# Recommendation model (DLRM): another order of the opening, nine tiles' last-table rows by SyncE

### Which function is being tuned?

```python
x = relu(dense_x @ bot_w0.T + bot_b0)          # 13 -> 512
x = relu(x @ bot_w1.T + bot_b1)                # -> 256
x = relu(x @ bot_w2.T + bot_b2)                # -> 128
ly = vmap(lambda W, idx: W[idx])(emb_W, lS_i)  # 26 tables, 2048 indices each
T = concatenate([x[:, None, :], transpose(ly, (1, 0, 2))], axis=1)
Z = einsum('bid,bjd->bij', T, T)
R = concatenate([x, Z[:, LI, LJ]], axis=1)     # 128 + 351
z = relu(R @ top_w0.T + top_b0)                # -> 1024
z = relu(z @ top_w1.T + top_b1)                # -> 1024
p = sigmoid(z @ top_w2.T + top_b2)
```

### What does the change do?

Dense samples come in pieces of 512, 512 and 1024 columns in place of two of 1024, and `bot_w0` is loaded by ScalarE's queue. The dots of tile 0 stand before and within the last round of the bottom network. `w_top1` is laid out by chunks, its splits are spread otherwise over the first phase, and the second top layer of tile 0 waits for half of the chunks at a time. SyncE fetches the last table's rows for nine tiles (2, 3, 5, 7, 9, 10, 12, 14, 15) in place of seven, into four places; VectorE makes the list of byte offsets, and the DMA takes such an offset from its register as it is, without the steps from row number to address. The loop over tiles 4 to 15 is written out.

```diff
 NT = BATCH // P
 
 BY_ROW = TABLES - 1
-FIRST_BY_ROW = 3
-TILES_BY_ROW = (NT - FIRST_BY_ROW + 1) // 2
+TILES_BY_ROW = (2, 3, 5, 7, 9, 10, 12, 14, 15)
+PLACES = 4
 AT_ONCE = 32
-BETWEEN = 8
+ROW_BYTES = 4 * D
+BETWEEN = {8: 24, 9: 24, 10: 16, 11: 16, 12: 8, 14: 8}
 
...
 def bottom(r):
-    layer0 = [("bottom0", 2 * r + 2, (r + 1) % 3), ("bottom0", 2 * r + 3, (r + 2) % 3)]
+    this, next_, third = (r + 2) % 3, r % 3, (r + 1) % 3
     if r == ROUNDS - 1:
-        return [("bottom1", r, r % 3), ("turn", 6), ("bottom2", r, r % 3)]
-    return [layer0[0], ("bottom1", r, r % 3), layer0[1], ("turn", 2 * r), ("split", 5 + r),
-            ("half", r + 1, (r + 1) % 3), ("turn", 2 * r + 1), ("bottom2", r, r % 3)]
+        return [("bottom1", r, this), ("bottom2", r, this)]
+    return [("bottom0", 2 * r + 2, next_), ("bottom1", r, this), ("bottom0", 2 * r + 3, third), ("turn", 2 * r),
+            ("split", 5 + r), ("half", r + 1, next_), ("turn", 2 * r + 1), ("bottom2", r, this)]
 
 
 PROLOGUE = (
-    [("split", 0), ("split", 1), ("split", 2), ("bottom0", 0, 2), ("bottom0", 1, 1), ("half", 0, 0),
-     ("split", 3), ("zeros",), ("split", 4)]
-    + bottom(0) + bottom(1) + bottom(2) + bottom(3)
-    + [("x in vecs",), ("x",), ("split", 8)])
+    [("split", 0), ("split", 1), ("split", 2), ("bottom0", 0, 1), ("bottom0", 1, 0), ("half", 0, 2),
+     ("split", 3), ("split", 4), ("rows",)]
+    + bottom(0) + bottom(1) + [("x in vecs",), ("x",)] + bottom(2) + [("turn", 6), ("split", 8), ("split", 9)])
...
-SPLITS_AFTER = {("dot", 0): 9, ("dot", 1): 10, ("dot", 2): 11, ("dot", 3): 12, ("pairs", 1): 13, ("flat",): 14,
-                ("flat part", 0): 15, ("flat part", 1): 16}
-FIRST = sum(([s, ("split", SPLITS_AFTER[s])] if s in SPLITS_AFTER else [s] for s in PHASE if s[0] != "left"), [])
+SPLITS_AFTER = {("dot", 1): (10,), ("turn", 0): (11,), ("pairs", 1): (12,), ("flat",): (13, 14),
+                ("flat part", 0): (15,), ("flat part", 1): (16,), ("z turn", 1): (17,)}
+FIRST = sum(([s] + [("split", n) for n in SPLITS_AFTER.get(s, ())] for s in PHASE if s[0] != "left"), [])
+BEFORE_D2, BEFORE_PAIRS = FIRST.index(("dot", 2)), FIRST.index(("pairs", 0))
+OPENING = [("bottom", PROLOGUE), ("tile", FIRST[:BEFORE_D2]), ("bottom", bottom(ROUNDS - 1)[:1]),
+           ("tile", FIRST[BEFORE_D2:BEFORE_PAIRS]), ("bottom", bottom(ROUNDS - 1)[1:]),
+           ("tile", FIRST[BEFORE_PAIRS:])]
...
+    def __init__(self, number):
+        self.number = number
+        self.half, self.pair = number % 2, number // 2
+        self.by_row = number in TILES_BY_ROW
+        self.nth_by_row = sum(t < number for t in TILES_BY_ROW)
...
+    table_bytes = tables.rearrange("(o t) r d -> o (t r d)", o=1).bitcast(mybir.dt.uint8)
...
-        w_top1 = nc.alloc_sbuf_tensor_at("w_top1", [P, 2, MT, TOP], F32R, offset=w_top1_at)
+        w_top1 = nc.alloc_sbuf_tensor_at("w_top1", [P, MT, 2, TOP], F32R, offset=w_top1_at)
...
-        spare = sb("spare", [P, 2, D], F32)
-        row_list = sb("row_list", [1, TILES_BY_ROW * P], I32)
-        row_lists = nc.dram_tensor("row_lists", (TILES_BY_ROW, P), I32, kind="Internal").ap()
+        spare = sb("spare", [P, PLACES, D], F32)
+        row_at = sb("row_at", [NT, P], I32)
...
-        RAW = ([("bot0", 0, 96, BOT1), ("dense", 0, 96, STAGED), ("bot1", 0, P, M1 * BOT2),
-                ("bot2", 0, P, M2 * D), ("dense", 1, 96, STAGED)]
+        RAW = ([("bot0", 0, 96, BOT1), ("dense", 0, 96, ROUND), ("bot1", 0, P, M1 * BOT2),
+                ("bot2", 0, P, M2 * D), ("dense", ROUND, 96, ROUND), ("dense", 2 * ROUND, 96, 2 * ROUND)]
                + [("top0", k, P, TOP) for k in range(4)] + [("top1", k, P, TOP) for k in range(MT)])
+        DENSE_RAWS = [n for n, raw in enumerate(RAW) if raw[0] == "dense"]
+        TOP0_RAWS, TOP1_RAWS = (next(n for n, raw in enumerate(RAW) if raw[0] == kind) for kind in ("top0", "top1"))
...
-            def fetch_rows(t, first, end):
-                place = (FIRST_BY_ROW // 2 + t) % 2
-                sp.load(numbers[0:end - first], row_list[0:1, t * P + first:t * P + end])
+            def fetch_rows(nth, first, end):
+                place, t = nth % PLACES, TILES_BY_ROW[nth]
+                sp.load(numbers[0:end - first], row_at[t:t + 1, first:end])
                 for p, number in zip(range(first, end), numbers):
-                    row = sp.snap(number, min_val=0, max_val=TABLES * ROWS - 1)
-                    sp.dma_start(spare[p:p + 1, place, :], table_rows[bass.ds(row, 1), :])\
-                      .then_inc(rows_by_sp[place], 16)
-            for arrived, halves in ((first_idx_in, slice(0, HALVES)), (idx_in, slice(HALVES, TILES * HALVES))):
-                sp.dma_start(rows[:, halves, :], indices[:, halves, :]).then_inc(arrived, 16)
+                    at = bass.RuntimeValue.of_register_unchecked(
+                        number, min_val=0, max_val=(TABLES * ROWS - 1) * ROW_BYTES)
+                    sp.dma_start(spare[p:p + 1, place, :].bitcast(mybir.dt.uint8),
+                                 table_bytes[0:1, bass.ds(at, ROW_BYTES)]).then_inc(rows_by_sp[place], 16)
+            sp.dma_start(rows[:, 0:HALVES, :], indices[:, 0:HALVES, :]).then_inc(first_idx_in, 16)
             fetched = 0
             for n, (kind, k, nrows, ncols) in enumerate(RAW):
                 if n >= SLOTS:
                     sp.wait_ge(low_made, n - SLOTS + 1)
-                if kind in ("bot0", "dense"):
-                    src = bot_w0 if kind == "bot0" else dense[:, k * STAGED:(k + 1) * STAGED]
+                if kind == "dense":
                     for c in range(3):
-                        sp.dma_start(staged[32 * c:32 * c + 32, n % SLOTS, 0:ncols], src)\
+                        sp.dma_start(staged[32 * c:32 * c + 32, n % SLOTS, 0:ncols], dense[:, k:k + ncols])\
                           .then_inc(raw_in[n % SLOTS], 16)
+                elif kind == "bot0":
+                    continue
                 else:
                     src = {"bot1": bot_w1, "bot2": bot_w2}.get(kind)
                     if src is None:
                         src = (top_w0 if kind == "top0" else top_w1)[:, k, :]
                     sp.dma_start(staged[:, n % SLOTS, 0:ncols], src).then_inc(raw_in[n % SLOTS], 16)
-                if n == 0:
+                if n == 3:
                     sp.dma_start(cols[:, :], columns).then_inc(cols_in, 16)
-                if n == 8:
+                if n == 4:
+                    sp.dma_start(rows[:, HALVES:TILES * HALVES, :], indices[:, HALVES:TILES * HALVES, :])\
+                      .then_inc(idx_in, 16)
+                if n == 9:
                     for row, values in ((b1_rows, top_b1), (w2_rows, top_w2)):
                         sp.dma_start(row[:, :, :].rearrange("p a n -> p (a n)"),
                                      values.to_broadcast([P, TOP])).then_inc(rows_in, 16)
-                    sp.wait_ge(rows_step, 8)
-                    sp.dma_start(row_lists.rearrange("t p -> p t"), rows[:, FIRST_BY_ROW::2, BY_ROW],
-                                 allow_slow_non_contiguous=True).then_inc(lists_out, 16)
-                if n == 9:
-                    sp.wait_ge(lists_out, 16)
-                    sp.dma_start(row_list[:, :], row_lists.rearrange("(o t) p -> o (t p)", o=1)).then_inc(list_in, 16)
-                if n > 9:
-                    if n == 10:
-                        sp.wait_ge(list_in, 16)
-                    fetch_rows(0, fetched, fetched + BETWEEN)
-                    fetched += BETWEEN
-            for t in range(TILES_BY_ROW):
-                if t >= 2:
-                    sp.wait_ge(turns, (FIRST_BY_ROW + 2 * (t - 2)) * NU + NU)
-                for at in range(fetched if t == 0 else 0, P, AT_ONCE):
-                    fetch_rows(t, at, min(at + AT_ONCE, P))
+                if n == 5:
+                    sp.dma_start(row_at[:, :], indices[:, :, BY_ROW].rearrange("p t -> t p"),
+                                 allow_slow_non_contiguous=True).then_inc(list_in, 16)
+                if n in BETWEEN:
+                    if fetched == 0:
+                        sp.wait_ge(list_step, 4)
+                    fetch_rows(0, fetched, fetched + BETWEEN[n])
+                    fetched += BETWEEN[n]
+            for nth in range(len(TILES_BY_ROW)):
+                if nth >= PLACES:
+                    sp.wait_ge(turns, (TILES_BY_ROW[nth - PLACES] + 1) * NU)
+                for at in range(fetched if nth == 0 else 0, P, AT_ONCE):
+                    fetch_rows(nth, at, min(at + AT_ONCE, P))
...
-                    if f == BY_ROW and k in range(FIRST_BY_ROW, NT, 2):
+                    if f == BY_ROW and k in TILES_BY_ROW:
                         continue
...
-            act.wait_ge(cols_in, 16)
-            nc.scalar.activation(probs[:, 0:1], cols[:, 0:1], ACT.Sigmoid)
+            for c in range(3):
+                nc.scalar.dma_start(staged[32 * c:32 * c + 32, 0, 0:BOT1], bot_w0).then_inc(raw_in[0], 16)
```

(184 more changed lines are left out.)

### What did one profiled run look like?

One profiled execution on the slowest core, in us unless ns is written; L12 is line 12 of the kernel. 1 busy time (PEld: TensorE's weight loads), 2 busy tenths in 40 slices (PEclk: granted clock), 3 DMA queues, 4 the chain that ended last, 5 costly groups with the idle time before them and its releaser, 6 DMA issues.

```text
span 556.9 us, 11366 instructions
## 1 busy us (share of the span) xinstructions
PE 521.8 (94%) x3192; PEld 445.1 (80%) x3192; DVE 269.6 (48%) x580; ACT 229.3 (41%) x504; POOL 389.2 (70%) x416
## 2 busy tenths in 40 slices
PE   1897878999999999999999999999999989999896
PEld 0686766989898988888888989888988869787775
DVE  3986675435444544445353444354444535353442
ACT  3464653534343352434253425344342425344241
POOL 6777776777777777777777777777777777777100
PEclk9998788999999999999999999999999999999999
DMA  7685453333333333333333333333333333332100
GB/s 165 198 141 160 125 165 50 54 55 55 55 54 55 55 58 53 55 54 55 58 51 55 53 54 54 55 53 56 52 55 53 55 53 56 51 55 52 19 2 1
DMA packets 19437, 36.96 MB, mean 66 GB/s; under 512 B 9489, under 2 KB 10641, under 8 KB 19394
## 3 DMA queue, kind: packets, MB, share of 16 engines
q0 software_dynamic: 13088, 26.83, 30.1%
q1 hardware_dynamic: 6210, 9.67, 6.3%
q10 hardware_dynamic: 96, 0.00, 0.0%
HBM read 36.46 MB, written 0.01 MB: 65 GB/s over the span
## 4 chain that ended last, share of the span: by engine, by line
PE 82%; POOL 5%; ACT 4%; issue 3%; DMA 3%; DVE 2%; SPq 1%; ACTq 0%; DVEq 0%
PE banks L842 29%; PE banks L783 20%; PE banks L693 10%; PE banks L818 7%; PE turned L717 6%; POOL ring L400 5%; PE banks L792 4%; PE banks L823 3%; PE banks L801 2%; DMA ring<-tables,rows 2%; DMA staged<-dense 1%; ACT z L496 1%; ACT vecs L459 1%; PE banks L758 1%; ACT dots L477 1%
## 5 line engine op out<-in xcount | busy, mean ns | idle before, releaser
L400 POOL DMA_INDIRECT ring<-tables,rows x409 | 388.0, 949 | 128.4 <-issue 120.8
L842 PE MATMUL banks<-w_top,z 128*128 128x512 f32 x768 | 196.9, 403 | 3.3 <-DVE w_top L572 1.9
L842 PEld LDWEIGHTS banks<-w_top,z 128*128 128x128 f32 x768 | 139.7, 190 | 33.1 <-ACT z L496 5.6
L783 PEld LDWEIGHTS banks<-vecs 128*123 128x123 f32 x1024 | 115.4, 191 | 5.1 <-issue 4.3
L783 PE MATMUL banks<-vecs 128*123 128x104 f32 x1024 | 117.7, 274 | 1.5 <-ACT vecs L459 1.3
L644 DVE COPY dots<-banks 32x208 f32<-32x208 f32 (+1 forms) x128 | 67.6, 528 | 68.2 <-PE banks L783 67.1
L430 ACT ACTIVATE vecs<-turned 128x512 f32<-128x512 f32 (+1 forms) x56 | 56.8, 1015 | 104.9 <-PE turned L717 104.6
L477 ACT ACTIVATE dots<-banks 32x208 f32<-32x208 f32 x128 | 67.8, 530 | 69.7 <-PE banks L783 68.9
L579 DVE COPY vecs<-turned 128x512 f32<-128x512 f32 (+1 forms) x56 | 56.1, 1002 | 44.7 <-PE turned L717 43.8
L717 PE MATMUL turned<-ident,ring 128*128 128x128 f32 x409 | 61.8, 274 | 4.8 <-DMA ring<-tables,rows 4.8
L717 PEld LDWEIGHTS turned<-ident,ring 128*128 128x128 f32 x409 | 49.4, 142 | 13.3 <-issue 5.5
(11 more groups left out here) (62 smaller groups left out, 365.1 us busy)
## 6 DMA issues: line engine op xcount, KB each, us to landing
spare<-tables SPq DMA_DIRECT2D x896, 0.5 KB
ring<-tables,rows POOLq DMA_INDIRECT x409, 3.4
staged<-top_w SPq DMA_DIRECT2D x12, 512.0 KB, 4.9
staged<-dense SPq DMA_DIRECT2D x6, 128.0 KB
staged<-bot_w SPq DMA_DIRECT2D x1, 512.0 KB
b_rows<-top_b SPq DMA_DIRECT2D x1, 512.0 KB, 5.9
w_rows<-top_w SPq DMA_DIRECT2D x1, 512.0 KB, 7.5
staged<-bot_w SPq DMA_DIRECT2D x3, 64.0 KB
```

The costliest lines, as they stand in the source:

```text
L400: nc.gpsimd.indirect_dma_start(out=ring[:, f, :], out_offset=None, in_=table_rows, in_offset=bass.IndirectOffsetOnAxis(ap=rows[:, k, f:f + ...
L783: last = nc.tensor.matmul(dot_banks[n][0:DOT_ROWS, g // 4, g % 4 * P:g % 4 * P + 4 * TABLES], group.rearrange("p q f -> p (q f)")[:, 0:DOT ...
L842: last = nc.tensor.matmul(C[:, c, :], z0[:, zs, k, :], w_top1[:, ws, k, outputs(c)], start=at == 0, stop=at == len(products) - 1)
```

### How long did it take before?

| what | value |
|---|---|
| device time, median of 3 | 556.72 us (556.53 to 557.31) |
| the profiled execution: device time, its span | 558.69 us, 556.9 us |
| busy: PE, DVE, ACT, POOL | 521.8, 269.6, 229.3, 389.2 us |
| gathers of GpSimd | 409, busy 388.0 us, mean 949 ns, 120.8 us of issue between them |
| POOL's longest wait for PE | 2.00 us, ends at 92.86 us |
| PE, first matmul; first dots | 12.33 us; 58.00 us |
| granted clock of PE, 40 to 60, 60 to 80, 80 to 100 us | 0.82, 0.84, 0.91 |
| granted clock of PE, 100 to 530 us | 1.00 |
| row DMAs of SyncE | 896, from 44.8 to 496.8 us, 225 ns each in its queue |

### Faster or slower?

The kernel needs nearly the same time, 0.48% less.

| what | before | after |
|---|---|---|
| device time, median of 20 runs | 557.58 us | 555.27 us |
| ratio, 95% interval | | 0.9952 (0.9943 to 0.9961) |
| span of the profiled execution | 556.9 us | 553.6 us |
| last gather of GpSimd starts | 517.47 us | 514.21 us |
| first matmul; first dots of tile 1 | 12.33; 97.25 us | 7.77; 83.11 us |

By the ratio the kernel is 0.48% faster, 2.7 us of 557.6 us; the medians themselves differ by 2.3 us. The spans of the two profiled executions differ by more, 3.3 us, as the one of the kernel before was among its slower executions (558.69 us). TensorE stands 97.25 - 83.11 = 14.1 us further ahead at the dots of tile 1; the gain at the end is less than a fifth of that.

What follows compares the result with a forecast made beforehand. The prediction took GpSimd's gathers as the bound: 556.7 us less 2.5 us for two gathers and 2 us of excess waits gives 552.2 us, with a little back for a lower clock 552.5 us, range 550.5 to 556.0 us.

Steps and rivals of the forecast that it cites:

- The side and the bound: Whole kernel: faster, at chance 0.77, with the end set by GpSimd's gathers though TensorE looks like the bound.
- the gather at 516.22 us: End of the kernel before: taken as the last gather, landing at 520.81 us, then a fixed tail of about 36 us.
- TensorE did not begin 24 us late: Start of the kernel before: the prediction had TensorE begin some 24 us late and catch up by the end.
- TensorE's earlier start isn't worth its own size: Opening: idle time and lower clock may shrink by 10 to 15 us, but TensorE only meets the gathers sooner.
- an earlier TensorE takes away the excess of GpSimd's waits for it, about 2 us: GpSimd's waits for TensorE, 5.9 us over twelve: their excess over usual issue goes, taking about 2 us off.
- The allowance of 0.3 us for a lower clock at the end: Last term of the sum: a little back for a lower clock after longer waits, from 552.2 to 552.5 us.
- 0.35 us a row with the loads: SyncE's row fetches: without address steps 0.35 us each, some 400 us in all, which fits nine tiles.
- the way to the other side: SyncE's rows: byte offset saves next to nothing, 0.5 us a row, TensorE waits in late tiles, about 650 us; slower 0.15.

### Why was the prediction right on the bound and too high on the gain?

The prediction was 552.5 us, 4.2 us less than the 556.7 us measured for the kernel before; measured were 555.27 us, in the upper part of the predicted range, against 557.58 us for the kernel before: 2.3 us less by the medians, 2.7 us by the ratio. The side and the bound were right, one term of the sum was too large. Two readings of the trace before were loose, without weight in the sum: the gather at 516.22 us is not the last, which started at 517.47 us, and TensorE did not begin 24 us late; its first matmul came at 12.33 us, and it was idle for 24.4 of the first 100 us.

**The main cause.** The gain is two gathers of GpSimd. GpSimd issues its gathers one behind the other, 0.95 us and 0.30 us of issue each, from 4 us to 515 us, and the last tile's phase can only follow the last of them. With nine tiles served by SyncE there are 407 gathers in place of 409. With the new opening kept and SyncE put back to seven tiles the kernel took 557.36 us, against 557.35 us before (ratio 0.9997, 0.9983 to 1.0011); the difference between that ratio and the change's 0.9952 is 0.45%, 2.5 us (give or take about 1 us by the two intervals), which is the size of two gathers at 1.25 us. Nine tiles with the old opening were not run.

**That TensorE's earlier start isn't worth its own size** was said and is shown. TensorE came 14.1 us earlier to the dots of tile 1. Extra products that gave back 11.8 us of it left the time at 554.97 us and the last gather at 514.20 us, where it had been at 514.21 us. In place of the time at the start TensorE waits for rows later: 9.0 us in all, 4.8 us before. With twelve gathers left out, 15.0 us of GpSimd's time, the span fell by 15.6 us, to 538.0 us: TensorE had been ready, and GpSimd held it.

**The step that failed: "an earlier TensorE takes away the excess of GpSimd's waits for it, about 2 us".** The excess did go: 5.9 us over twelve waits became 3.1 us over ten, at 0.30 us of usual issue each an excess of about 2.3 us down to 0.1 us. But the prediction took nothing off for what the opening does to GpSimd itself:

| last gather's start, by the two profiles | us |
|---|---|
| two gathers less, 2 x 1.25 | -2.5 |
| excess waits for TensorE | -2.25 |
| first gather at 4.32 us in place of 3.69 us | +0.63 |
| gathers that took longer (what is left of the sum) | +0.86 |
| 517.47 to 514.21 us | -3.26 |

So the term was 2.25 - 0.63 - 0.86 = 0.8 us in the profiles in place of 2 us. With the new opening and seven tiles the last gather started at 516.69 us, the same 0.8 us sooner than before, and in the timed runs of that kernel the gain is not to be told from zero.

What the 0.86 us are made of is open. In the changed kernel's profile 0.81 us of them lie between the first gather and the 61st: 77.76 us, against 77.49 us before, of which 0.54 us were excess waits. With seven tiles, and the same opening, this stretch took 77.11 us, only 0.16 us more than before, and 0.68 us were lost behind it, 2 ns a gather. So longer gathers in the opening are no fixed price of it. The first gather came later because the first indices did: VectorE began on them at 3.13 us in place of 2.50 us. ScalarE's three loads of the bottom weights now start at 0.76 us, together with the load of the indices; that these loads are what delays it is read from that order alone and was not tried. The allowance of 0.3 us for a lower clock at the end was not needed: from the last gather's start to the end of the span there are 39.4 us in both profiles. (With seven tiles it was 40.8 us in the profile, with a granted clock of 0.79 from 520 to 528 us, so such a loss can come.)

**SyncE keeps up, and only thanks to the byte offsets.** The estimate was 0.35 us a row with the loads; measured were 0.40 us. That still ended the 1152 rows at 489.1 us, 25 us ahead of the last gather, and TensorE's waits show none for SyncE's rows. With the address steps put back it was 0.49 us a row, TensorE waited 74.9 us for SyncE's rows, and the kernel took 632.67 us. That case had been named as the way to the other side, at about 650 us: near enough in mechanism and size, and it doesn't hold for the change as made.

### What carries over to other kernels?

A busy share of 94% doesn't make an engine the bound. Ask of each engine when it last had nothing to wait for: GpSimd at 70% busy issued gathers without a pause worth the name from start to end, and the time was its count of gathers times 1.25 us, with what stands ahead of the first and behind the last. An engine that catches up with such a stream gives back at the end whatever it gains at the start; move work off the stream first, and check that the engine which takes it over has the time for it.

### What did the runs show of the hardware?

The address of a row can cost a good part of its transfer's issue: SyncE's DMA itself is 225 to 228 ns in its queue either way, yet a row with its loads took 0.49 to 0.50 us from a row number and 0.40 us from a byte offset that was already in the register.

Not all gathers are equal in the opening. Between 4 and 72 us of the changed kernel nineteen took 0.99 to 1.25 us in place of 0.94 us, and each of these but the first ran while VectorE had an operation with two inputs from SBUF, such as these (the gather first, then VectorE's operations):

```profile
71.84 1.15 POOL L401 DMA_INDIRECT ring<-tables,rows  x1 [0.30 <-issue]
```

```profile
71.74 1.43 DVE L585 TENSOR_TENSOR w_top<-staged,w_top 128x256 fp32r<-128x256 f32 x4
```

In this trace it goes with the start: of the 56 gathers behind the first up to 78 us, 25 began while such an operation ran, and 18 of these were long. Of the 31 others none was, though 11 of them still ran when such an operation began.

The Trainium skill, page "SBUF — State Buffer", section "SBUF: two separate sides", says that VectorE and GpSimd share one pair of ports, which an operation of VectorE with two SBUF inputs locks against a GpSimd operation that reads SBUF. The coincidence here agrees with it, with 0.05 to 0.31 us lost on a gather; no run here took such operations away, so it isn't shown to be the cause. How many gathers are hit differs from trace to trace: with the same opening and seven tiles 11 of the 24 that began so were long, and the stretch to the 61st gather was 0.65 us shorter than in the changed kernel.
